# Query and key stacks of 48 rows, two heads in each half of the partitions

### What is the reference?

```python
x_norm = x * jax.lax.rsqrt(var + EPS) * norm_scale
q = apply_rope((x_norm @ Wq).reshape(b, seq, 16, 8))
k = apply_rope((x_norm @ Wk).reshape(b, seq, 16, 8))
v = (x_norm @ Wv).reshape(b, seq, 16, 8)
scores = jnp.einsum('bthd,bshd->bhts', q, k) / jnp.sqrt(jnp.float32(8)) + causal
weights = jax.nn.softmax(scores, axis=-1)
out = jnp.einsum('bhts,bshd->bthd', weights, v).reshape(b, seq, d) @ Wo
```

### Which lines change?

Zero rows 48 to 95 go: each half of the partitions holds two heads, heads 0 and 1 at rows 0 to 50 and heads 2 and 3 at rows 64 to 114, 48 rows of parts and three of the maximum. A score matmul reads 48 or 51 rows instead of 96 or 99. The heads are taken in the order 0, 2, 1, 3, so that consecutive heads lie in different halves; pieces of 256 columns and less hold two heads of one half, and a step of 128 columns has two pieces and two masks where it had one of each. Each stack transfer is split in two by halves, with twelve issues a group for six. The stacks are no longer zeroed at the start; the ones are set in four memsets of 32 partitions.

```diff
-KA = 96
+KA = 6 * D
 KM = KA + 3
+HALF = 64
+TWINS = (0, 2, 1, 3)
...
-        qst = [stacks([HG, T], BF16) for _ in range(2)]
-        kst = [stacks([HG, T], BF16) for _ in range(2)]
+        qst = [stacks([HG // 2, T], BF16) for _ in range(2)]
+        kst = [stacks([HG // 2, T], BF16) for _ in range(2)]
+        def rows_of(stack, j, rows):
+            r0 = HALF * (j // 2)
+            return stack[r0:r0 + rows, j % 2, :]
...
-        HP = [{P: 4, 2 * P: 2}.get(w, 1) for w in WIDTH]
+        HP = [2 if w <= 2 * P else 1 for w in WIDTH]
...
-        MASKS = [(1 if HP[k] == HG else 2) if DIAGONAL[k] else 0 for k in range(NS)]
+        MASKS = [2 if DIAGONAL[k] else 0 for k in range(NS)]
...
+        def heads_of(k, p):
+            return [TWINS[p]] if HP[k] == 1 else [2 * p, 2 * p + 1]
+        def pair_of(k, z):
+            return slice(z, z + 3, 2) if HP[k] == 1 else slice(2 * z, 2 * z + 2)
-        UNITS = [(tb, j) for tb in range(TT) for j in range(HG)]
+        UNITS = [(tb, j) for tb in range(TT) for j in TWINS]
...
                     for row, part, rows in moves:
-                        heads = src[bass.ds(n * HG, HG), part:part + rows, :]
-                        sp.dma_start(dst[row:row + rows, :, :], heads.rearrange("h r t -> r h t")).then_inc(stage_in, 16)
+                        for z in range(2):
+                            heads = src[bass.ds(n * HG + 2 * z, 2), part:part + rows, :]
+                            sp.dma_start(dst[HALF * z + row:HALF * z + row + rows, :, :],
+                                         heads.rearrange("h r t -> r h t")).then_inc(stage_in, 16)
...
-                    last = mm(PA[:, max_bank(u) + s0 // 512, 0:sw], qst[par][0:KA, j, tb * P:(tb + 1) * P],
-                              kst[par][0:KA, j, s0:s0 + sw], start=True, stop=True)
+                    last = mm(PA[:, max_bank(u) + s0 // 512, 0:sw], rows_of(qst[par], j, KA)[:, tb * P:(tb + 1) * P],
+                              rows_of(kst[par], j, KA)[:, s0:s0 + sw], start=True, stop=True)
...
-                for h in range(HP[k]):
+                for h, j in enumerate(heads_of(k, p)):
                     last = mm(PB[:, (BEFORE[k] + p) % 2, h * w:(h + 1) * w],
-                              kst[par][0:KM, HP[k] * p + h, s * P:(s + 1) * P],
-                              qst[par][0:KM, HP[k] * p + h, c * W + off:(c + 1) * W], start=True, stop=True)
+                              rows_of(kst[par], j, KM)[:, s * P:(s + 1) * P],
+                              rows_of(qst[par], j, KM)[:, c * W + off:(c + 1) * W], start=True, stop=True)
...
-                for st_ in (*qst, *kst):
-                    last = nc.gpsimd.memset(st_[:, :, :].rearrange("p j t -> p (j t)").bitcast(F32), 0.0)
-                last.then_inc(stacks_set, 1)
-                pool.wait_ge(stacks_set, 1)
-                for st_ in kst:
-                    last = nc.gpsimd.memset(st_[KA:P, :, :].rearrange("p j t -> p (j t)").bitcast(F32), ONE_PAIR)
-                last.then_inc(stacks_set, 1)
-                pool.wait_ge(stacks_set, 2)
+                pool.wait_ge(rs1_ready, 1)
+                for i, st_ in enumerate(kst):
+                    for z in range(2):
+                        if i + z:
+                            pool.wait_ge(stacks_set, 2 * i + z)
+                        rows = st_[HALF * z + HALF // 2:HALF * (z + 1), :, :]
+                        nc.gpsimd.memset(rows.rearrange("p j t -> p (j t)").bitcast(F32),
+                                         ONE_PAIR).then_inc(stacks_set, 1)
+                pool.wait_ge(stacks_set, 4)
```

More of the change, by code:

```diff
@@ L156, in __call__ @@
                     return flat
-                names = "abcd"[:len(shape)]
+                names = "abcde"[:len(shape)]
                 return flat.rearrange(f"p ({' '.join(names)}) -> p {' '.join(names)}",
@@ L220, in build @@
         mres = w2([CT, HG])
-        mp = w2([2, CT, 3, HG], BF16)
+        mp = w2([2, CT, 2, 3, HG // 2], BF16)
         mT = w2([2, W], BF16)
@@ L487, in load_stack @@
                     for row, part, rows in moves:
-                        heads = src[bass.ds(n * HG, HG), part:part + rows, :]
-                        sp.dma_start(dst[row:row + rows, :, :], heads.rearrange("h r t -> r h t")).then_inc(stage_in, 16)
+                        for z in range(2):
+                            heads = src[bass.ds(n * HG + 2 * z, 2), part:part + rows, :]
+                            sp.dma_start(dst[HALF * z + row:HALF * z + row + rows, :, :],
+                                         heads.rearrange("h r t -> r h t")).then_inc(stage_in, 16)
             def load_m(n, par, c):
                 sp.wait_ge(mT_ready, 2 * n + c + 1)
-                sp.dma_start(qst[par][KA:KM, :, c * W:(c + 1) * W], mT[0:3 * HG, c, :]).then_inc(m_in, 16)
-            sp.wait_ge(stacks_set, 2)
+                for z in range(2):
+                    sp.dma_start(qst[par][HALF * z + KA:HALF * z + KM, :, c * W:(c + 1) * W],
+                                 mT[3 * HG // 2 * z:3 * HG // 2 * (z + 1), c, :]).then_inc(m_in, 16)
+            sp.wait_ge(stacks_set, 4)
             sp.wait_ge(parts_out, 1 + 96 * NCH * (B - 1))
@@ L758, in turn_m @@
                     last = tr(PD[0:3 * HG, 0:W // 2].bitcast(BF16)[:, i * P:(i + 1) * P],
-                              mp[:, c, i].rearrange("p r j -> p (r j)"), identb[:, :])
+                              mp[:, c, i].rearrange("p z r j -> p (z r j)"), identb[:, :])
                 last.then_inc(m_turned, 1)
@@ L837, in project_out @@
                 last.then_inc(wo_ready, 1)
-            pe.wait_ge(stage_in, 96)
+            pe.wait_ge(stage_in, 192)
             for u in range(EARLY):
@@ L900, in pe_group @@
                     if s == 0:
-                        pe.wait_ge(m_in, 16 * (2 * n + c + 1))
+                        pe.wait_ge(m_in, 32 * (2 * n + c + 1))
                     units = () if final else units_of[k]
@@ L913, in pe_group @@
                             if u == 0:
-                                pe.wait_ge(stage_in, 96 * (n + 2))
+                                pe.wait_ge(stage_in, 192 * (n + 2))
                             score_max(n + 1, 1 - par, u)
@@ L1059, in take_m @@
                 if not (isinstance(n, int) and n == 0):
-                    act.wait_ge(m_in, 16 * (2 * n + c - 1))
+                    act.wait_ge(m_in, 32 * (2 * n + c - 1))
                 av(mT[0:3 * HG, c, :], PD[0:3 * HG, 0:W // 2].bitcast(BF16), ACT.Copy).then_inc(mT_ready, 1)
@@ L1124, in act_group @@
                         act.wait_ge(scored, NP_ * n + BEFORE[k] + p + 1)
-                        av(probs[:, k % SLOTS, hp * p:hp * (p + 1), off:W],
+                        j = heads_of(k, p)[0]
+                        av(probs[:, k % SLOTS, j:j + hp, off:W],
                            PB[:, (BEFORE[k] + p) % 2, 0:hp * w].rearrange("p (h t) -> p h t", h=hp),
@@ L1291, in pool_group @@
                         hold(pool, exp_ready, NP_ * n + BEFORE[k] + (z + 1) * PIECES[k] // nm)
-                        pr = probs[:, k % SLOTS, z * HG // nm:(z + 1) * HG // nm, off:off + P]
+                        pr = probs[:, k % SLOTS, pair_of(k, z), off:off + P]
                         nc.gpsimd.affine_select(out=pr, in_=pr, pattern=[[0, HG // nm], [1, P]],
@@ L1568, in split_m @@
                 k = 3 * (2 * n + c)
-                m = mx[:, c, :, :]
+                m = mx[:, c, :, :].rearrange("p i (z j) -> p i z j", z=2)
+                rest = mres[:, :, :].rearrange("p i (z j) -> p i z j", z=2)
                 dve.wait_ge(max_taken, 32 * n + 16 * (c + 1))
@@ L1572, in split_m @@
                     dve.wait_ge(m_turned, 2 * n + c - 1)
-                v.tensor_scalar(mp[:, c, :, 0, :], m, -1.0, None, ALU.mult).then_inc(split_chain, 1)
+                v.tensor_scalar(mp[:, c, :, :, 0, :], m, -1.0, None, ALU.mult).then_inc(split_chain, 1)
                 dve.wait_ge(split_chain, k + 1)
-                v.scalar_tensor_tensor(mres[:, :, :], m, -1.0, mp[:, c, :, 0, :], ALU.mult,
+                v.scalar_tensor_tensor(rest, m, -1.0, mp[:, c, :, :, 0, :], ALU.mult,
                                        ALU.subtract).then_inc(split_chain, 1)
                 dve.wait_ge(split_chain, k + 2)
-                v.tensor_copy(mp[:, c, :, 1, :], mres[:, :, :]).then_inc(split_chain, 1)
+                v.tensor_copy(mp[:, c, :, :, 1, :], rest).then_inc(split_chain, 1)
                 dve.wait_ge(split_chain, k + 3)
-                v.tensor_tensor(mp[:, c, :, 2, :], mres[:, :, :], mp[:, c, :, 1, :], ALU.subtract).then_inc(m_split, 1)
+                v.tensor_tensor(mp[:, c, :, :, 2, :], rest, mp[:, c, :, :, 1, :], ALU.subtract).then_inc(m_split, 1)
             def norm_o(n, c):
```

### What does the profiler show before the change?

One profiled execution on the slowest core, in us unless ns is written; L12 is line 12 of the kernel. 1 busy time (PEld: TensorE's weight loads), 2 busy tenths in 40 slices (PEclk: granted clock), 3 DMA queues, 4 the chain that ended last, 5 costly groups with the idle time before them and its releaser, 6 DMA issues.

```text
span 1064.3 us, 18659 instructions
## 1 busy us (share of the span) xinstructions
PE 832.3 (78%) x4971; PEld 415.6 (39%) x4971; DVE 763.5 (72%) x1908; ACT 538.3 (51%) x1012; POOL 367.1 (34%) x464
## 2 busy tenths in 40 slices
PE   2658778577648888888888887888887888788887
PEld 1446455455313333342333433333342433334244
DVE  5786868877498777677767777776776877677733
ACT  0324333242104665747647475664757557475663
POOL 4332443726262323423233242332423233142312
PEclk9889889899757988999889899988989899898899
DMA  6000020101331201011010101101011010201002
GB/s 192 15 1 2 1 59 0 34 26 30 60 74 17 31 2 32 1 31 16 14 31 1 31 2 30 30 1 31 1 30 23 9 30 0 31 1 30 1 21 60
DMA packets 26894, 27.50 MB, mean 26 GB/s; under 512 B 3025, under 2 KB 20305, under 8 KB 26705
## 3 DMA queue, kind: packets, MB, share of 16 engines
q1 hardware_dynamic: 26832, 26.87, 12.5%
HBM read 18.08 MB, written 8.39 MB: 25 GB/s over the span
## 4 chain that ended last, share of the span: by engine, by line
PE 52%; DVE 19%; issue 12%; ACT 7%; DMA 5%; POOL 2%; SPq 1%; DVEq 1%; ACTq 0%; POOLq 0%
PE PC L774 12%; PE PB L749 10%; PE PA L738 8%; PE PD L796 5%; DMA area<-kparts 5%; DVE PA L1563 5%; ACT area L1125 4%; PE PA L627 2%; PE PA L619 2%; PE PA L581 2%; PE PD L806 2%; PE PD L814 1%; SPq L489 1%; DVE area L1429 1%; PE PC L555 1%
## 5 line engine op out<-in xcount | busy, mean ns | idle before, releaser
L1563 DVE CUSTOM_DVE_ANT_0 PA<-PA,strip 128x896 f32<-128x896 f32 (+7 forms) x512 | 383.7, 775 | 145.4 <-PE PA L738 114.5
L1125 ACT ACTIVATE area<-PB 128x512 f32<-128x512 f32 (+1 forms) x608 | 328.9, 577 | 283.1 <-PE PB L749 278.1
L738 PE MATMUL PA<-area 96*128 96x512 bf16 (+3 forms) x768 | 216.6, 355 | 86.3 <-DVE area L1563 63.4
L1293 POOL TENSOR_SCALAR_AFFINE_SELECT area<-area 128x256 f32<-128x256 f32 (+1 forms) x224 | 100.3, 451 | 476.2 <-ACT area L1125 476.2
L749 PE MATMUL PB<-area 99*128 99x512 bf16 (+3 forms) x768 | 224.0, 347 | 19.4 <-ACT area L1125 15.6
L774 PE MATMUL PC<-area 128*32 128x512 f32 (+3 forms) x1536 | 178.1, 539 | 0.1
L738 PEld LDWEIGHTS PA<-area 96*128 96x128 bf16 x768 | 68.5, 102 | 161.3 <-DVE area L1563 111.0
L749 PEld LDWEIGHTS PB<-area 99*128 99x128 bf16 x768 | 70.3, 101 | 156.5 <-ACT area L1125 115.4
L555 PE MATMUL PC<-ident,area 128*128 128x128 f32 x128 | 22.8, 307 | 74.9 <-DVE area L1461 44.1
L1563 DVE DVE_READ_ACCUMULATOR2_ANT area<- 128x1 f32 x512 | 72.5, 142 | 0.0
L796 PE MATMUL PD<-w_gu,area 128*128 128x176 f32 x256 | 60.3, 364 | 6.9 <-ACT area L1061 6.4
(11 more groups left out here) (144 smaller groups left out, 1161.8 us busy)
## 6 DMA issues: line engine op xcount, KB each, us to landing
qparts<-area SPq DMA_DIRECT2D x24, 128.0 KB, 2.3
kparts<-area SPq DMA_DIRECT2D x24, 128.0 KB, 2.3
area<-qparts SPq DMA_DIRECT2D x16, 192.0 KB
area<-kparts SPq DMA_DIRECT2D x16, 192.0 KB
x_all<-in SPq DMA_DIRECT2D x4, 512.0 KB, 3.8
area<-qparts SPq DMA_DIRECT2D x16, 128.0 KB
area<-kparts SPq DMA_DIRECT2D x16, 128.0 KB
out<-area SPq DMA_DIRECT2D x8, 256.0 KB, 2.3
```

The lines of the kernel that those rows point to most:

```text
L738: last = mm(PA[:, max_bank(u) + s0 // 512, 0:sw], qst[par][0:KA, j, tb * P:(tb + 1) * P], kst[par][0:KA, j, s0:s0 + sw], start=True, stop= ...
L1125: av(probs[:, k % SLOTS, hp * p:hp * (p + 1), off:W], PB[:, (BEFORE[k] + p) % 2, 0:hp * w].rearrange("p (h t) -> p h t", h=hp), ACT.Exp).t ...
L1293: nc.gpsimd.affine_select(out=pr, in_=pr, pattern=[[0, HG // nm], [1, P]], compare_op=ALU.is_ge, fill=0.0, base=0, channel_multiplier=-1). ...
L1563: v.tensor_tensor_reduce(scores, scores, strip[:, T - w:T], 1.0, -3.4e38, ALU.add, ALU.max, mx[:, tb // CT, tb % CT, j:j + 1]).then_inc(ma ...
```

### What were the times without the change?

| What | Value |
| --- | --- |
| Time, median of 3 runs (range) | 1068.67 us (1067.21 to 1075.65) |
| Span of the profiled execution | 1064.3 us |
| PE busy | 832.3 us (78%) |
| DVE busy | 763.5 us (72%) |
| ACT busy | 538.3 us (51%) |
| POOL busy | 367.1 us (34%) |
| Chain that ended last | PE 52%, DVE 19%, issue 12%, ACT 7%, DMA 5%, POOL 2% |
| Row maximum, DVE L1563 | x512, 383.7 us busy |
| Exponentials, ACT L1125 | x608, 328.9 us busy |
| Score matmuls, PE L738 and L749 | x768 each, 216.6 and 224.0 us busy |

### What happened to the run time?

Run time went up by 5.4%.

The changed kernel takes 1140.78 us, the median of four executions (1120.17 to 1174.14), against 1067.94 us for the kernel before (1063.9 to 1075.65): slower, with a ratio of 1.0537, 95% interval 1.0479 to 1.0596. Ratios here leave out executions more than 1.5% above the fastest of their kernel, the two longest of the changed kernel, so this one is lower than the ratio of the medians. The time of the four goes with TensorE's mean granted clock: 1120.17 us at 0.817, 1133.64 at 0.793, 1147.91 at 0.777, 1174.14 at 0.757. The kernel before had 0.899 in its profiled execution.

The account below looks back on a forecast made before the run. The prediction took TensorE to bound the sixteen groups of second-layer heads. It summed 1068.7 - 46 (overlap) + 8 (added pieces) - 5 (start) = 1026 us, 8 in 10 between 990 and 1060.

Parts of the forecast that it names:

- The clock: In the sixteen groups: no term for a lower TensorE clock, only a possible fall after a longer stall for the stacks.
- The halves overlap: In score matmuls: two row halves work at once, as column strips do, for roughly half of neighbours in instruction order.
- The worth of the overlap: In score matmuls: a quarter off their 11.6 us in a group's chain, 2.9 us a group, 46 us in sixteen.
- The added pieces: In the 128-wide steps: two pieces with two exponentials and two masks add about 0.5 us a group, 8 us in all.
- The stacks' landing: In the stack loads: twelve issues instead of six; the chain's 6.55 us wait for the last holds within a microsecond.
- The start: At the kernel's start: with the zeroing gone from beside eight VectorE normalizations, 5 us come back.
- The rival for slower: Halves don't overlap, stacks 2.5 us later in fifteen groups, TensorE's clock falls after the stall: about 1105 us; slower 0.08.

### Why was the prediction wrong?

The main cause: score matmuls of 48 and 51 rows instead of 96 and 99 bring TensorE's granted clock down, and with it everything that TensorE does. The rows taken away were zeros that changed no result and cost no time: at the full clock a score matmul takes 0.39 us on 99 rows and on 51. With the cut to 48 and 51 rows alone, all heads in one half of the partitions and nothing overlapping, the kernel took 1265.31 us against 1068.07, at a mean clock of 0.721 against 0.899. With 64 and 67 rows it took 1192.74 us. The changed kernel loses less, 1140.78 us at 0.777 in its profile. At like clocks its groups are about 3 us shorter than with the cut alone (54.7 and 54.9 us at 0.66, against 57.4 at 0.67 and 58.3 at 0.65), and its clock is higher. That overlap does both is likely but not shown, since its stacks also land sooner and no run parts the two.

Point by point:

- **The clock.** This is the step that failed. The prediction's sum had no term for the clock: it took the clock to stay as it was, with a fall after a longer stall for the stacks as the only danger. Instead the clock sat at 1.2 GHz in stretches like that from 400 to 420 us, where TensorE was busy for 18.04 of 20 us. It fell there in the course of three waits for VectorE, 0.99 us the longest, and the kernel before went through the same three waits at the full clock. Two groups of one execution, with the same VectorE and ScalarE work, took 43.88 us at a mean of 0.92 and 57.78 us at 0.62. From the first stack issue to the last, fifteen intervals, the mean interval went from 45.7 us (273.39 to 959.12 us before) to 51.0 (267.75 to 1032.09 after). The size of the missing term in the two profiled executions, as an estimate: had each of the last fourteen of these intervals taken as long as a group at a clock of 0.92 did, 43.88 us after and 44.85 before, they would have been 107 us shorter after and 16 us shorter before, so the lower clock cost about 90 us. With the cut to 48 and 51 rows alone a group of 67.30 us sat at 1.2 GHz nearly throughout with TensorE busy for 64.58. The Trainium skill, page "TensorE: Matmul & The Clock Gate", section "What's actually happening", has the clock set by how busy TensorE has been recently; by that rule alone, with busy as the profile counts it, that group would not sit at the low level. The traces here differ: of two kernels with the same instructions the one with fewer rows got the lower clock, 0.721 against 0.899, and the measurement decides.
- **The halves overlap.** The prediction read from the column strips of the products with V that row halves would work at once, and they do: a score matmul and a row maximum's start 0.01 us apart where they were 0.23 apart. The Trainium skill, the same page, section "Why this matters for your kernels", has matmuls of different row groups run at once, with starts at most 4 ns apart; the trace agrees, with 0.01 us, its smallest step. One row was read short: the four 176-column matmuls that the prediction put at 0.60 us, the chain's part of them, take 0.76 us in the timeline, which makes the column strips' gain larger and leaves the step as it was.
- **The worth of the overlap was too large.** A quarter of the 11.6 us that score matmuls have in the chain of a group, 2.9 us, was taken off the time. Compare one group of each kernel at a clock of 0.92: the busy times of the two score lines add up to 24.6 us after (12.5 and 12.1) and to 27.3 before (13.3 and 14.0), which is 2.7 us less, but these times lie in part over each other: TensorE as a whole is busy 1.65 us less (36.38 for 38.03), and the group is only 1.0 us shorter. TensorE waited longer for others: for VectorE's row maxima, ahead of the row maximum's matmuls, 3.7 us where it was 1.8, and for ScalarE's exponentials, ahead of the score matmuls, 1.6 where it was 0.8. Against the new order, pieces and masks on full rows, whose three groups at that clock took 45.2 to 45.5 us, it is 1.5 us shorter. So even at an undiminished clock the change is worth about 24 us in sixteen groups before the added pieces and 16 us after them, an estimate from one group of the changed kernel, where the prediction had 46. The overlap's own part is smaller still by as much as the sooner stacks are worth, which shortened a stall by 1.7 us.
- **The added pieces.** They were put at 8 us. The new order, pieces and masks alone, on full rows, took 1079.93 us, 12 us more than the 1068.07 us of the kernel before beside it (8 to 17 by the interval).
- **The stacks' landing.** It was to hold within a microsecond, with later stacks as the way to end slower. This missed too, to the good: in the chain of waits the last transfer's 6.55 us became 2.08, and TensorE's stall for it went from 2.56 to 0.88 us in those two groups (from 20.1 to 2.6 us over the whole run), although twelve issues take 5.1 us (2.49 and 2.64) where six took 2.3 (1.15 and 1.19). The transfers themselves became shorter, as told below.
- **The start.** The 5 us held: the stacks' first issue came 5.6 us earlier (267.75 us for 273.39), with the zeroing gone from beside VectorE's normalizations, which then took 4.23 us for 11.39; the kernel with the cut to 48 and 51 rows alone, which keeps the zeroing, issued them at 273.99.
- **The rival for slower.** It had no overlap, later stacks and a clock that falls after the longer stall, for about 1105 us. That is on the right side by the wrong way: the halves do overlap and the stacks land sooner. Only the falling clock was in it, as a consequence of a stall, and it had no price: 2.5 us in fifteen groups, the added pieces and the start alone make 1068.7 + 37.5 + 8 - 5 = 1109 us, above the figure that was given.

What stays open: the overlap wasn't timed with the clock held up, so its worth there rests on single groups. Nor do the runs tell whether the clock goes by the number of rows or by how many matmuls lie within one half of the partitions: with 64 and 67 rows the row maxima's do and the scores' don't.

### What carries over to other kernels?

Rows of zeros in a matmul cost TensorE no time here, and they kept its clock up; before a contraction is cut to fewer rows, look at the granted clock of the stretch, and time the cut alone. A gain in TensorE's busy time counts only at the clock that the new kernel is granted: put the windows of two groups at equal clock side by side, and then the clocks. Work packed into parts of the array shortened the path here only until the next engine's results were waited for.

### What did the runs show of the hardware?

- With the same instructions, order and columns, score matmuls of 96 and 99 rows went with a mean granted clock of 0.888 to 0.899, those of 64 and 67 rows with 0.763 to 0.818, and those of 48 and 51 rows with 0.715 to 0.731, over all executions that were timed side by side. Beyond the 48 and 51 these rows held zeros alone: rows of zeros were enough to hold the clock up. Whether rows of data would hold it up more wasn't run.
- The same stack bytes moved faster when the destination lay in both halves of the partitions, with each transfer split in two. Over the whole run the queue took 12.5% of 1064.3 us before, 133 us, and 8.1% of 1146.2 us after, 93 us, for 26.87 and 26.88 MB and 1248 more packets. For a group's load the queue's part is this, first before (from 500 to 512 us), then after (523 to 534 us):

```profile
q1 hardware_dynamic: 456, 0.79, 42.4%
```

```profile
q1 hardware_dynamic: 528, 0.79, 24.4%
```

That is 5.1 us of 12 against 2.7 of 11. With 48 rows in the lower half alone the queue took 10.5% of 1262.0 us, 133 us as before, so it isn't the row count that the matmuls read. The place and the split of the transfers changed together, and no run parts them. The Trainium skill, page "SBUF — State Buffer", section "Door 1: The DMA port swizzle (why `[64,N]` ≈ `[32,N]`)", has the partitions from 64 on reached through other ports than those below; the traces agree with that, with 2.7 us where it was 5.1.
- VectorE's normalizations at the start grew with the GpSimd memsets beside them: eight took 11.39 us beside 10.8 us of memsets (7.05 us on 128 partitions, 3.72 us on 32), and 4.23 us beside 4.06 us of memsets on 32 partitions. Eight of them in the next batch of the first phase, after the memsets, took 2.14 us.
